# Adding x to 20 of 25 row tiles on TensorE, 14 of them loaded into PSUM before the batch norm is known

**Trace summary.** The page is one execution under the profiler, slowest core; times in us unless marked ns, Lnnn a source line. Parts: engine busy times, 40 slices in busy tenths (PEclk is TensorE's granted clock), DMA queues, the critical chain, the costliest instruction groups (busy, mean ns, idle before and its releaser), DMA issues.

```text
span 534.8 us, 12108 instructions
## 1 busy us (share of the span) xinstructions
PE 450.0 (84%) x3338; PEld 412.6 (77%) x3338; DVE 311.3 (58%) x1009; ACT 100.3 (19%) x210; POOL 380.1 (71%) x410
## 2 busy tenths in 40 slices
PE   2888988988988988988988988988988988988873
PEld 1888977887887877877887877877877887978762
DVE  7566665555655555565555555565564555555476
ACT  6022022021022022022022022022021022020155
POOL 6777777777777777777777777777777777777122
PEclk9999899989989999999989999999998989999988
DMA  8495333333333333333333333333333333333006
GB/s 247 119 297 153 102 104 108 104 102 108 104 102 108 105 102 106 107 101 106 108 101 105 107 101 105 108 103 103 108 103 103 108 103 103 109 106 105 7 15 228
DMA packets 29544, 60.48 MB, mean 113 GB/s; under 512 B 7552, under 2 KB 17036, under 8 KB 29532
## 3 DMA queue, kind: packets, MB, share of 16 engines
q0 software_dynamic: 18768, 51.23, 33.1%
q1 hardware_dynamic: 10350, 8.90, 5.2%
q10 hardware_dynamic: 414, 0.20, 0.1%
HBM read 57.10 MB, written 3.20 MB: 113 GB/s over the span
## 4 chain that ended last, share of the span: by engine, by line
POOL 40%; issue 24%; PE 23%; DVE 7%; DVEq 3%; ACT 1%; DMA 1%; POOLq 1%; ACTq 0%
POOL rows L284 40%; PE sums L749 11%; PE proj L718 10%; DVEq L562 2%; DVE ring L540 1%; DVE ln_stats L652 1%; ACT z L442 1%; DMA rows<-in_x,staged 1%; DVE ring L551 1%; DVE ring L553 1%; DVE z L647 1%; DVE select L534 0%; DVEq L551 0%; POOLq L322 0%; PE proj L827 0%
## 5 line engine op out<-in xcount | busy, mean ns | idle before, releaser
L284 POOL DMA_INDIRECT rows<-in_x,staged x391 | 371.1, 949 | 121.0 <-issue 115.4
L749 PE MATMUL sums<-select,rows 128*128 128x128 f32 x1564 | 268.3, 296 | 63.4 <-DVE select L534 31.9
L749 PEld LDWEIGHTS sums<-select,rows 128*128 128x128 f32 x1564 | 214.5, 199 | 97.0 <-issue 49.0
L540 DVE TENSOR_TENSOR ring<-ring,sums 128x256 f32 x391 | 165.0, 422 | 158.3 <-PE sums L749 154.5
L718 PE MATMUL proj<-ring,w_sb 128*128 (+1 forms) x1664 | 251.2, 282 | 0.7 <-DVE ring L553 0.7
L718 PEld LDWEIGHTS proj<-ring,w_sb 128*128 128x128 f32 x1664 | 222.8, 199 | 0.9 <-DVE ring L553 0.9
L534 DVE TENSOR_SCALAR select<-lattice,key 128x128 f32<-128x128 f32 x391 | 120.3, 308 | 9.2 <-DVE ring L553 5.9
L351 ACT ACTIVATE staged<-source 128x4 int32 (+1 forms) x97 | 19.7, 205 | 344.6 <-PE sums L749 344.4
L398 ACT ACTIVATE ring<-zeros 128x2048 f32 x23 | 43.9, 1910 | 0.0
L551 DVE TENSOR_TENSOR ring<-ring (+1 forms) x24 | 10.2, 427 | 39.4 <-issue 39.4
L354 ACT ACTIVATE agg_t<-proj 128x128 f32 (+1 forms) x52 | 14.4, 277 | 69.2 <-PE proj L718 69.2
(11 more groups left out here) (78 smaller groups left out, 71.1 us busy)
## 6 DMA issues: line engine op xcount, KB each, us to landing
rows<-in_x,staged POOLq DMA_INDIRECT x391, 2.8
z<-in_x SPq DMA_DIRECT2D x1, 3072.0 KB
w_sb<-in_L_gnn_weight SPq DMA_DIRECT2D x1, 2048.0 KB
out<-z SPq DMA_DIRECT2D x3, 640.0 KB
out<-z SPq DMA_DIRECT2D x1, 512.0 KB
out<-z SPq DMA_DIRECT2D x1, 384.0 KB
out<-z SPq DMA_DIRECT2D x1, 256.0 KB
src_rows<-in_src ACTq DMA_DIRECT2D x1, 192.0 KB
```

The lines of the kernel that those rows point to most:

```text
L284: pool.indirect_dma_start(out=rows[0:edges, slot, :], out_offset=None, in_=x[:, :], in_offset=bass.IndirectOffsetOnAxis(ap=indices, axis=0 ...
L540: dve.tensor_tensor(ring[:, :, :, bass.ds(at, WINDOW)], ring[:, :, :, bass.ds(at, WINDOW)], sums[:, k % SUM_SLOTS, 0:DIM].rearrange("p (h ...
L749: last = pe.matmul(sums[:, k % SUM_SLOTS, h * P:(h + 1) * P], rows[:, k, h * P:(h + 1) * P], select[:, k % SEL_SLOTS, :, :].rearrange("p r ...
```

**Starting point.**

| what | before |
|---|---|
| time, median of three | 535.91 us |
| profiled execution: its own time, span | 536.59 us, 534.8 us |
| gathers on GpSimd (L284), 391 | 371.1 us busy, 949 ns each |
| TensorE's wait for the last gathers (at 493.52) | 1.36 us |
| last projection (L718, 64 matmuls) | 498.98 to 506.39 us |
| shift of the second batch norm (L523) ends | 509.47 us |
| first row transposed (L829) | 509.33 us |
| first statistics of a row tile (L652) | 511.98 us |
| statistics of the third tile | 514.05 us |
| last layer norm shift (L670) ends | 530.59 us |
| the two DVE norms (L692) | 530.63 (0.54 us), 531.09 (0.40 us) |

**Computes.**

```python
all_h = jnp.einsum('ni,rio->nro', h, weight)
msg = all_h[src, rel]
agg = jax.ops.segment_sum(msg, dst, num_segments=h.shape[0])
mean = jnp.mean(agg, axis=0)
var = jnp.mean(jnp.square(agg - mean), axis=0)
out = (agg - mean) * jax.lax.rsqrt(var + BN_EPS) * gamma + beta   # batch norm, per feature
x = _layernorm(x + out)                                            # layer norm, per node
```

**Modification.** x is added by TensorE for 20 tiles, by VectorE for 5 (2, 7, 12, 17, 22). Two neighbouring tiles of TensorE share a bank, and their x goes in with one matmul of 512 columns (`load_rows`). Two of the banks are loaded among the last chunk sums, four after the last projection, one when half 0 of the last tile has been copied; four are loaded a second time, once the norms of the tiles in them are done. The first halves of the rows run five tiles ahead of the second halves. VectorE's five tiles share one slot, the free bank `proj` 1. The sets, the pieces of the affine step and the division of the norms are changed with it. In the diff the branch for unsorted edges is left out.

```diff
@@ -62,15 +62,20 @@
 GROUP = 5
 GROUPS = TILES // GROUP
-SETS = [(0, 5), (5, 10), (10, 15), (15, 19), (19, 22), (22, TILES)]
-ACT_PIECES = [[(0, 4)], [(0, 1), (1, 3), (3, 6), (6, 10), (10, 15)]]
-ACT_EARLY = 4
-POOL_PIECES = [[(4, 10), (10, 15), (15, 20), (20, TILES)], [(15, 20), (20, TILES)]]
-PE_ADDS = (1, 3, 6, 8, 13, 14, 18, 20, 23)
-POOL_NORMS, DVE_NORMS = (12, 16, 17, 19, 21), (23, 24)
-ROW_SLOTS = 4
+SETS = [(0, 5), (5, 10), (10, 15), (15, 18), (18, 22), (22, TILES)]
+ACT_PIECES = [[(0, 5)], [(0, 1), (1, 3), (3, 6)]]
+POOL_PIECES = [[(5, 10), (10, 15), (15, 20), (20, TILES)], [(6, 10), (10, 15), (15, 20), (20, TILES)]]
+ROW_BANKS = [("turned", 0, (0, 1)), ("turned", 1, (3, 4)), ("sums", 3, (5, 6)), ("sums", 0, (8, 9)),
+             ("sums", 1, (10, 11)), ("sums", 2, (13, 14)), ("proj", 0, (15, 16)),
+             ("turned", 0, (18, 19)), ("turned", 1, (20, 21)), ("sums", 3, (23,)), ("sums", 0, (24,))]
+FIRST_BANKS = 7
+DVE_ADDS = tuple(t for t in range(TILES) if all(t not in tiles for _, _, tiles in ROW_BANKS))
+POOL_NORMS, DVE_NORMS = DVE_ADDS, (24,)
+HALF_LEAD = 5
 def build(nc, x, src, dst, rel, weight, gamma, beta, out):
@@ -201,14 +206,24 @@
             eng.dma_start(to[last_full:REST_CHUNKS, FULL_BLOCKS, 0:LAST_EDGES],
                           last_chunk(v)).then_inc(done, 16)
-        dve_adds = [t for t in range(TILES) if t not in PE_ADDS]
+        def row_bank(t):
+            return next(b for b, (_, _, tiles) in enumerate(ROW_BANKS) if t in tiles)
+        def bank_of(b):
+            name, n, _ = ROW_BANKS[b]
+            return {"turned": turned, "sums": sums, "proj": proj}[name][:, n, :]
         def row_slot(t):
-            if t in PE_ADDS:
-                n = PE_ADDS.index(t) % ROW_SLOTS
-                return (proj if n < HALVES else turned)[:, n % HALVES, 0:DIM]
-            return sums[:, dve_adds.index(t) % ROW_SLOTS, 0:DIM]
+            if t in DVE_ADDS:
+                return proj[:, 1, 0:DIM]
+            b = row_bank(t)
+            at = ROW_BANKS[b][2].index(t) * DIM
+            return bank_of(b)[:, at:at + DIM]
+        def bank_done(t):
+            return t + 1 if t in DVE_ADDS else ROW_BANKS[row_bank(t)][2][-1] + 1
         def bn_step(h, n):
@@ -375,7 +390,7 @@
                 act.wait_ge(tail, bn_step(h, 2))
                 act.activation(bn_sd[:, h:h + 1], bn[:, h, 1:2], ACT.Sqrt, bias=eps[:, 0:1]).then_inc(bn_sd_ready, 1)
                 act.wait_ge(bn_ready, h + 1)
-                for piece in ACT_PIECES[h][:ACT_EARLY]:
+                for piece in ACT_PIECES[h]:
                     affine(h, *piece)
             act.wait_ge(flag_ready, 1)
@@ -435,11 +450,9 @@
                 act.wait_ge(ln_ready, end)
                 act.activation(ln_sd[:, first:end], ln[:, first:end, 1],
                                ACT.Sqrt, bias=eps[:, 0:1]).then_inc(ln_sd_ready, 1)
-                for piece in ACT_PIECES[1][ACT_EARLY + g:ACT_EARLY + g + 1]:
-                    affine(1, *piece)
                 act.wait_ge(ln_shift_ready, g + 1)
                 for t in [t for t in range(first, end) if t in act_norms]:
-                    act.activation(z[:, t, :], row_slot(t) if t in PE_ADDS else z[:, t, :], ACT.Identity,
+                    act.activation(z[:, t, :], z[:, t, :] if t in DVE_ADDS else row_slot(t), ACT.Identity,
                                    bias=ln_shift[:, t:t + 1], scale=ln_rs[:, t:t + 1]).then_inc(normed, 1)
@@ -638,18 +651,19 @@
             batch_norm(1)
-            dve.sem_inc(z_ready, ROW_SLOTS)
             dve.wait_ge(x_in, 32)
             def add_row(t):
-                dve.wait_ge(row_ready, t + 1)
-                if t not in PE_ADDS:
+                if t in DVE_ADDS:
+                    dve.wait_ge(row_ready, t + 1)
                     dve.tensor_tensor(z[:, t, :], z[:, t, :], row_slot(t), ALU.add).then_inc(z_ready, 1)
             def row_stats(t):
-                if t not in PE_ADDS:
-                    dve.wait_ge(z_ready, dve_adds.index(t) + 1 + ROW_SLOTS)
-                dve.bn_stats(ln_stats[:, t, :], row_slot(t) if t in PE_ADDS else z[:, t, :]).then_inc(z_stats, 1)
+                if t in DVE_ADDS:
+                    dve.wait_ge(z_ready, DVE_ADDS.index(t) + 1)
+                else:
+                    dve.wait_ge(row_ready, bank_done(t))
+                dve.bn_stats(ln_stats[:, t, :], z[:, t, :] if t in DVE_ADDS else row_slot(t)).then_inc(z_stats, 1)
             def aggregate(g):
@@ -689,7 +703,7 @@
             shift(last)
             dve.wait_ge(ln_shift_ready, len(SETS))
             for t in DVE_NORMS:
-                dve.tensor_scalar(z[:, t, :], row_slot(t) if t in PE_ADDS else z[:, t, :], ln_rs[:, t:t + 1], ln_shift[:, t:t + 1],
+                dve.tensor_scalar(z[:, t, :], z[:, t, :] if t in DVE_ADDS else row_slot(t), ln_rs[:, t:t + 1], ln_shift[:, t:t + 1],
                                   ALU.mult, ALU.add).then_inc(dve_normed, 1)
@@ -738,6 +752,12 @@
                 last = pe.matmul(proj[0:1, 1, 4 * q:4 * q + 4], ones[0:n, 0:1], broken[0:n, :, q],
                                  start=True, stop=True)
             last.then_inc(broken_counted, 1)
+            def load_rows(b):
+                tiles = ROW_BANKS[b][2]
+                pe.matmul(bank_of(b)[:, 0:len(tiles) * DIM], ident[:, :],
+                          z[:, tiles[0]:tiles[-1] + 1, :].rearrange("p t f -> p (t f)"), start=True, stop=False)
             pe.wait_ge(flag_ready, 1)
             bad = pe.value_load(violations[0:1, 0:1], min_val=0, max_val=1)
             with pe.If(bad < 1):
@@ -764,6 +784,9 @@
                 for k in range(REST):
                     c = PHASES * PHASE + k
                     sum_chunk(c, k % PHASE, PHASES + k // PHASE)
+                    if k < 2:
+                        pe.wait_ge(x_in, 32)
+                        load_rows(k)
                     if k == FOLD_LAG:
                         pe.wait_ge(window_added, c - FOLD_LAG + SUM_SLOTS)
                     if FOLD_LAG <= k < start:
@@ -777,6 +800,12 @@
                 pe.wait_ge(margin_folded, PHASES + 1)
                 project((TILES - 1) % RING_TILES * P, range(STEPS),
                         [(agg_copied[o], PHASES + 3) for o in range(HALVES)], projected)
+                pe.wait_ge(window_added, CHUNKS + SUM_SLOTS)
+                for b in range(2, FIRST_BANKS - 1):
+                    load_rows(b)
+                pe.wait_ge(agg_copied[0], PHASES + 4)
+                load_rows(FIRST_BANKS - 1)
+                pe.wait_ge(agg_copied[1], PHASES + 4)
             with pe.Else():
...
@@ -806,28 +835,35 @@
                         last.then_inc(g_summed, 1)
                         pe.wait_ge(g_copied, (t + 1) * HALVES)
                         project(0, range(STEPS), [(g_agg, (t + 1) * HALVES)] * HALVES, [g_projected] * HALVES)
-            pe.wait_ge(x_in, 32)
...
+            def turn_half(t, h):
+                if t in DVE_ADDS:
+                    if h == 0 and t != DVE_ADDS[0]:
+                        pe.wait_ge(z_ready, DVE_ADDS.index(t))
+                elif h == 0 and row_bank(t) >= FIRST_BANKS and t == ROW_BANKS[row_bank(t)][2][0]:
+                    used = next(tiles for name, n, tiles in ROW_BANKS if (name, n) == ROW_BANKS[row_bank(t)][0:2])
+                    wait_normed(pe, used[0], used[-1] + 1)
+                    load_rows(row_bank(t))
+                pe.wait_ge(*affine_done(h, t))
+                part = agg_t[:, h, NODE_0 + t * P:NODE_0 + (t + 1) * P]
+                to = row_slot(t)[:, h * P:(h + 1) * P]
+                if t in DVE_ADDS:
+                    return pe.transpose(to, part, ident[:, :])
+                return pe.matmul(to, part, ident[:, :], start=False, stop=(h == HALVES - 1 and t + 1 == bank_done(t)))
+            for t in range(HALF_LEAD):
+                turn_half(t, 0)
             for t in range(TILES):
-                to = row_slot(t)
-                if t in PE_ADDS:
-                    if PE_ADDS.index(t) >= ROW_SLOTS:
-                        before = PE_ADDS[PE_ADDS.index(t) - ROW_SLOTS]
-                        wait_normed(pe, before, before + 1)
-                    pe.matmul(to, ident[:, :], z[:, t, :], start=True, stop=False)
-                else:
-                    pe.wait_ge(z_ready, dve_adds.index(t) + 1)
-                for h in range(HALVES):
-                    pe.wait_ge(*affine_done(h, t))
-                    part = agg_t[:, h, NODE_0 + t * P:NODE_0 + (t + 1) * P]
-                    if t in PE_ADDS:
-                        last = pe.matmul(to[:, h * P:(h + 1) * P], part, ident[:, :], start=False, stop=(h == HALVES - 1))
-                    else:
-                        last = pe.transpose(to[:, h * P:(h + 1) * P], part, ident[:, :])
-                last.then_inc(row_ready, 1)
+                turn_half(t, 1).then_inc(row_ready, 1)
+                if t + HALF_LEAD < TILES:
+                    turn_half(t + HALF_LEAD, 0)
```

(24 more changed lines are left out.)

**Outcome.** Slower: a run takes 0.95% more time than it did.

The changed kernel takes 541.18 us (median of four runs, 540.48 to 542.26) against 536.17 us before (a median of four here): ratio 1.0095, 95% interval 1.0077 to 1.0114. It is 5 us slower, where 533.5 us was forecast. The profiled execution has a span of 539.0 us against 534.8.

What follows compares the result with a forecast made beforehand. Gathers on GpSimd were taken to set the pace until about 490 us, and a nearly full VectorE the stretch after the last projection's batch norm and first rows. Terms: -3.2 - 0.4 + 1.2 = -2.4 us, giving 533.5 us, range 531.3 to 535.9.

Steps and rivals of the forecast that it cites:

- the start: After the last projection: five loads (4.3 us) and eight halves bring first statistics to about 512.5 us, against 511.98 before.
- The two loads among the last chunk sums: Before the last projection: an estimated 0.87 us each, mostly absorbed by the 1.36 us wait for the last gathers.
- The slower outcome: After the projection: half clock for TensorE doubles loads and halves, first statistics slip 6 us, about 539 us; chance slower 0.12.
- The saving on VectorE: From 514.05 us on: four adds in place of 14, ten at 0.32 us, 3.2 us less.
- the waits put against the saving: VectorE's waits as TensorE waits for adds in the shared slot and pays reloads of 0.87 us: 1.2 us more.
- The 0.4 us of a saved norm at the end: At the end of the kernel: one norm fewer on VectorE, 0.4 us less.
- the forecast of a small gain: Whole kernel: 2.4 us less, 533.5 us; chance 0.42 of faster by over 0.5%, 0.46 of within 0.5%.

**Why the prediction was wrong.**

**The main cause: a standstill of TensorE that depends on the place of its instructions, in all likelihood a fetch of them.** The change made the kernel 5 us slower (ratio 1.0095), and 3.3 us of that are a standstill of TensorE of 2.04 us, twelve instructions (six passes with their weight loads) behind the jump over the unused branch, and the lower granted clock (0.51 and 0.50 for 2.75 us) that followed it. With code that never runs added, so that only the place of the instructions shifted by 96, the standstill and the low clock were gone and the ratio was 1.0033; with a shift of 256 both were back and the ratio was 1.0092. So the place is shown to be the cause. For a fetch speaks the queue that carries instructions: a packet of 0.02 MB began there at 510.0 to 510.4 us in the changed kernel and in both with unused code, and a second one followed before 515.5 us only in the two that stood still. Not shown is what TensorE waited for: the trace names nothing, and the first packet was over some 1.5 us before TensorE went on.

The Trainium skill, page "Runtime: NRT & Kernel Launch", section "Instruction fetch mechanics", states that instructions come in blocks of 16 KiB (256), and that a taken branch out of the fetched window costs a fetch before execution can go on. The trace agrees in the size of the packets, 0.02 MB; the standstill came twelve instructions behind the jump, not at its target.

**The step that failed first** was the start: five loads (4.3 us) and eight halves (1.7 us) would bring VectorE's first statistics 6.1 us after the last projection, which the sum took for no loss against the 5.59 us before, as VectorE would soon stand where it stood. The loads and halves cost what the rows said, and without the standstill (96 unused instructions added) the first statistics came 6.44 us after it. With it they came after 9.76 us. The start was right in its terms and lacked one: it took for granted that TensorE's instructions are there. That a jump was to be made, right in front of work that sets the end, could be read in the program. The two loads among the last chunk sums showed no cost: the last projection ended at 505.79 us, and at 506.39 before.

**The slower outcome was named, with another trigger.** The forecast's way to be slower was half the clock for loads and halves after the projection, +6 us. The loads ran at 1.00. Half the clock came later, after the standstill, and cost about 1.1 us: from the product where it stood still to the first statistics TensorE and VectorE needed 2.75 us in place of about 1.64. So the forecast's figure for the slower case, about 539 us, came near the measured 541.18 by another way, which is luck.

**The saving on VectorE was sized rightly.** Ten adds at 0.32 us, 3.2 us, were to go from the stretch with VectorE full, and eleven in all; VectorE's busy time fell by 4.0 us over the span, where eleven adds and one norm of 0.4 us make 3.9.

**The second step that failed: the waits put against the saving were sized too small.** Even without the standstill the kernel was 0.33% slower than before, 537.4 us, where 535.9 was the upper end of the forecast. The waits were estimated at 1.2 us, for TensorE only. VectorE waited 2.8 us for TensorE and 2.2 us for ScalarE's roots; from the first statistics to the last shift it took 19.27 us, against 18.61 before, in spite of the adds saved. The cause named was right: five tiles share one slot. With the first halves of these tiles no longer turned ahead, the waits for TensorE fell to 0.2 us, that stretch to 17.11 us and the time by 2.2 us, to a ratio of 0.9988. The roots were forgotten: a set of four norms on ScalarE stands ahead of the last root, and VectorE waits 1.5 us for it.

**The 0.4 us of a saved norm at the end were not there.** From the last shift to the end it took 4.21 us before and 4.18 after. With the tie to the slot gone, taking the last root earlier brought the last shift forward by 0.8 us and the time by nothing: the store of the set before started 0.27 us later, behind its norms, and the last store where it had started. The end therefore did not hang on VectorE's last shift alone.

So the forecast of a small gain holds in its sign only, and only for the kernel without the standstill and without the tie to the slot: with both removed it was 0.6 us (0.12% of 536 us) faster, where 2.4 us was said.

**What to carry to other kernels.**

Where a program jumps over a branch, look at what stands on the path right behind the jump, and whether an idle time there may have hidden a fetch that the new work exposes. (Here the kernel before moved an instruction packet between 507.5 and 510 us, and TensorE was idle until 509.33; that the idle time hid a fetch was not tested.) A standstill that the profile calls "issue", between two instructions without a wait, was the mark here. Test it with code that never runs: here the standstill came and went with the place of the code, while every wait of the program stayed as it was. And before letting one engine run ahead, see which buffer it has to give back first: the lead of five tiles was spent on one slot that tied it to the other engine at each fifth tile.

**What the runs showed of the hardware that was not expected.**

The same instructions took 537.4 or 541.0 us depending on unused code alone, 0.7% of the whole kernel: a comparison of two versions of this kernel carries that much of chance. A standstill of TensorE of 2.04 us (2.29 in another run) was followed by half the granted clock (0.50 to 0.54) for at least 2.7 us, so that the one of 2.04 us cost 3.3 us in all.
